# Non-local attention on eight cores: 22 instead of 18 probability tiles added on GpSimd, the rest summed in one round of TensorE column groups

**Profiler page.** The page is one execution under the profiler, slowest core; times in us unless marked ns, Lnnn a source line. Parts: engine busy times, 40 slices in busy tenths (PEclk is TensorE's granted clock), DMA queues, the critical chain, the costliest instruction groups (busy, mean ns, idle before and its releaser), DMA issues. The chain is left out here.

```text
span 839.1 us, 16250 instructions; the slowest of 8 cores (824.9 to 839.1 us)
## 1 busy us (share of the span) xinstructions
PE 678.8 (81%) x6720; PEld 358.1 (43%) x6720; DVE 542.3 (65%) x865; ACT 339.5 (40%) x725; POOL 284.8 (34%) x188
## 2 busy tenths in 40 slices
PE   8999999999998887999774667788867778873476
PEld 3443333333335666766532443233334323323455
DVE  3366656656547777899928554865694586488525
ACT  2234444444444448566313334145414325612113
POOL 5027665665683003899810000140041040012200
PEclk8589999999999899999986877979999979997579
DMA  3210000000000000000000000000000000000001
GB/s 66 63 20 2 2 1 1 1 2 1 1 1 1 2 2 2 3 2 4 3 1 1 0 1 1 0 2 1 0 1 1 0 1 0 1 0 1 2 2 41
DMA packets 14498, 4.92 MB, mean 6 GB/s; under 512 B 12632, under 2 KB 14425, under 8 KB 14425
## 3 DMA queue, kind: packets, MB, share of 16 engines
q1 hardware_dynamic: 13981, 3.67, 2.1%
q10 hardware_dynamic: 444, 0.21, 0.1%
HBM read 3.07 MB, written 0.80 MB: 5 GB/s over the span
## 5 line engine op out<-in xcount | busy, mean ns | idle before, releaser
L388 DVE TENSOR_REDUCE nl_part<-nl_banks 112x1 f32<-112x448 f32 x196 | 111.5, 617 | 80.7 <-PE nl_banks L213 80.1
L453 POOL TENSOR_TENSOR nl_added<-nl_added,nl_probs 128x448 f32<-128x448 f32 x112 | 127.1, 1135 | 49.2 <-DVE nl_nmax_cols L402 23.1
L362 ACT ACTIVATE nl_probs<-nl_banks 128x448 f32<-128x448 f32 (+1 forms) x175 | 85.8, 541 | 91.3 <-PE nl_banks L263 91.1
L213 PE MATMUL nl_banks<-nl_phi,nl_theta 32*112 32x448 f32 x392 | 111.5, 638 | 1.5 <-DVE nl_part L388 1.5
L1519 POOL TENSOR_TENSOR nodes<-tokens,gat_rows 128x896 f32<-128x896 f32 x8 | 16.7, 2082 | 257.0 <-DVE tokens L1601 257.0
L254 PE MATMUL nl_banks<-nl_theta,nl_phi 32*128 32x448 f32 (+1 forms) x350 | 90.3, 570 | 0.0
L964 POOL TENSOR_TENSOR nodes<-tri_area,tri_v2s 128x1792 f32<-128x1792 f32 x20 | 79.8, 4029 | 16.3 <-ACT tri_area L802 9.4
L964 DVE TENSOR_TENSOR tri_area<-tri_area,tri_banks 128x1792 f32<-128x1792 f32 x36 | 71.1, 2013 | 3.4 <-ACT tri_banks L868 3.2
L1319 PE MATMUL gat_banks<-gat_gather,nodes 128*64 128x98 f32 (+1 forms) x448 | 48.5, 370 | 28.4 <-POOL nodes L1524 14.3
L1319 PEld LDWEIGHTS gat_banks<-gat_gather,nodes 128*64 128x64 f32 x448 | 29.8, 168 | 56.1 <-issue 28.6
L1331 PE MATMUL gat_banks<-gat_xg,gat_wqk 128*128 128x480 f32 (+2 forms) x80 | 44.5, 646 | 11.4 <-DVE gat_xg L1550 11.4
(11 more groups left out here) (236 smaller groups left out, 1214.6 us busy)
## 6 DMA issues: line engine op xcount, KB each, us to landing
out_dram<-fft_Y SPq DMA_DIRECT2D x8, 98.0 KB
gat_wvp<-in_graph_wvp_dram SPq DMA_DIRECT2D x2, 192.0 KB
nl_x_in<-in_x_dram SPq DMA_DIRECT2D x1, 320.0 KB
nl_x_in<-in_x_dram SPq DMA_DIRECT2D x1, 304.0 KB
nl_x_in<-in_x_dram SPq DMA_DIRECT2D x2, 128.0 KB, 4.0
gat_wqk<-in_graph_wqk_dram SPq DMA_DIRECT2D x1, 256.0 KB
fft_tab<-in_dft_dram SPq DMA_DIRECT2D x1, 146.0 KB, 2.7
tri_wo<-in_L_conv_Wo_dram SPq DMA_DIRECT2D x8, 8.0 KB
```

The lines of the kernel that those rows point to most:

```text
L213: mm = pe.matmul(bank[0:TT, 0:NQ], projected[THETA][r:r + D, q:q + TT], projected[PHI][r:r + D, kc * NQ:(kc + 1) * NQ], start=True, stop=True)
L362: act.activation(probs[0:KT[m], i % PROBS, :], ps[0:KT[m], S_BANKS[i % 4], 0:NQ], ACT.Exp).then_inc(probs_ready, 1)
L388: dve.tensor_reduce(part[:, t, kc:kc + 1], ps[0:TT, BANK[n], 0:NQ], AX.X, ALU.max).then_inc(dve_out, 1)
L453: pool.tensor_tensor(to, probs[:, tile_of(c, 0) % PROBS, :] if m == 1 else to, probs[:, tile_of(c, m) % PROBS, :], ALU.add).then_inc(adds_ ...
```

**Starting point.**

| | before |
|---|---|
| time, median of three runs | 836.24 us (835.5 to 842.26) |
| profiled execution: time, span | 840.95 us, 839.1 us (core 3, the slowest) |
| spans of the other cores | 824.9 to 836.9 us |
| TensorE busy in the span | 678.8 us (81%) |
| VectorE, ScalarE, GpSimd busy | 542.3, 339.5, 284.8 us |
| TensorE busy from 54 to 258 us (seven chunks) | 201.0 us of 204.0 |
| GpSimd's adds (line 453) | 119 adds, each 1.13 us |

**Reference program.**

```python
xf = x.reshape(b, n, c)                                   # n = 3136 positions
theta = jnp.einsum('bnc,cd->bnd', xf, w_theta) + b_theta  # d = 32
phi = jnp.einsum('bnc,cd->bnd', xf, w_phi) + b_phi
g = jnp.einsum('bnc,cd->bnd', xf, w_g) + b_g
f = jax.nn.softmax(jnp.einsum('bnd,bmd->bnm', theta, phi), axis=-1)
y = jnp.einsum('bnm,bmd->bnd', f, g)
out = jnp.einsum('bnd,do->bno', y, w_out) + b_out
return x + out.reshape(b, h, w, -1)
```

**Modification.** GpSimd adds 22 of a chunk's 25 tiles (18 before). The job `Z` then has four operands, the sum and three tiles, one for each column group, where it had eight. The 25th tile is taken over all 128 partitions: the rows of `g` and of a second set of ones that belong to no key are zero. In `values` the 25th tile's queries are split into four parts of 112 (`TT`), one for each column group. The memsets of `ones` and `g` for this are on VectorE, at the start.

```diff
--- before.py
+++ after.py
@@ -82,7 +82,7 @@
 
     QUADS = (NK + 3) // 4
     quad = lambda q: range(4 * q, min(4 * q + 4, NK))
-    ADDED = 18
+    ADDED = 22
 
     RESTS = 15
     PROBS = 12
@@ -144,7 +144,7 @@
         g = sb("g", [P, NK, D])
         part, nmax, left = sb("part", [TT, PER, QC]), sb("nmax", [TT, PER]), sb("left", [TT, 2, PER])
         nmax_cols = sb("nmax_cols", [TT, PER, 2, D], BF16)
-        probs, added, ones = sb("probs", [P, PROBS, NQ]), sb("added", [P, 2, NQ]), sb("ones", [P, D])
+        probs, added, ones = sb("probs", [P, PROBS, NQ]), sb("added", [P, 2, NQ]), sb("ones", [P, 2, D])
         warm = sb("warm", [P, 512], BF16)
         y, ysum = sb("y", [P, 2, PER * 2, ROW]), sb("ysum", [P, 2, PER * 2, ROW])
         rec = sb("rec", [P, NT])
@@ -156,12 +156,12 @@
         x_first, x_rest = sem("x_first"), sem("x_rest")
         side_mm, act_out, dve_out = sem("side_mm"), sem("act_out"), sem("dve_out")
         nmax_step, nmax_ready = sem("nmax_step"), sem("nmax_ready")
-        adds_done = sem("adds_done")
+        adds_done, ones_set = sem("adds_done"), sem("ones_set")
         score_mm, probs_ready, pv_done = sem("score_mm"), sem("probs_ready"), sem("pv_done")
         y_ready, rec_ready, out_ready = sem("y_ready"), sem("rec_ready"), sem("out_ready")
         out_of = {"act": act_out, "dve": dve_out}
         block = ctx.enter_context(nc.Block())
-        CLEARED = 5
+        CLEARED = 6
         WARMING, WARM_AT_P, WARM_AT_R = 10, 3, 6
 
         @block.sync
@@ -227,10 +227,10 @@
                 if what == "Z":
                     pe.wait_ge(probs_ready, tile_of(m, NK - 1) + 1)
                     pe.wait_ge(adds_done, adds_of(m, ADDED - 1))
-                    summed = [(P, added[:, m % 2, :])] + [(KT[t], probs[0:KT[t], tile_of(m, t) % PROBS, :]) for t in range(ADDED, NK)]
-                    for k, (rows, tile) in enumerate(summed):
-                        r = 32 * (k % 4)
-                        mm = pe.matmul(bank[r:r + D, 0:NQ], ones[0:rows, :], tile, start=(k < 4), stop=(k + 4 >= len(summed)))
+
+                    summed = [(0, added[:, m % 2, :])] + [(int(t == NK - 1), probs[:, tile_of(m, t) % PROBS, :]) for t in range(ADDED, NK)]
+                    for k, (short, tile) in enumerate(summed):
+                        mm = pe.matmul(bank[32 * k:32 * k + D, 0:NQ], ones[:, short, :], tile, start=True, stop=True)
                 mm.then_inc(side_mm, 1)
 
             def at_of(c, m):
@@ -271,8 +271,16 @@
                     free(Y_BANK)
                 if c and q == 0:
                     pe.wait_ge(y_ready, c)
-                for k, m in enumerate(tiles):
-                    mm = pe.matmul(ps[32 * k:32 * k + D, Y_BANK, 0:NQ], g[0:KT[m], m, :], probs[0:KT[m], tile_of(c, m) % PROBS, :], start=(q == 0), stop=(m + 4 >= NK))
+                if len(tiles) == 1:
+
+                    pe.wait_ge(cleared, CLEARED)
+                    m = tiles[0]
+                    for k in range(4):
+                        qs = slice(TT * k, TT * k + TT)
+                        mm = pe.matmul(ps[32 * k:32 * k + D, Y_BANK, qs], g[:, m, :], probs[:, tile_of(c, m) % PROBS, qs], start=False, stop=True)
+                else:
+                    for k, m in enumerate(tiles):
+                        mm = pe.matmul(ps[32 * k:32 * k + D, Y_BANK, 0:NQ], g[:, m, :], probs[:, tile_of(c, m) % PROBS, :], start=(q == 0), stop=False)
                 mm.then_inc(pv_done, 1)
 
 
@@ -375,7 +383,10 @@
             dve.memset(nmax_cols[:, :, :, :], 0.0).then_inc(cleared, 1)
             dve.memset(y[:, :, :, :], 1.0).then_inc(cleared, 1)
             dve.memset(ysum[:, :, :, :], 1.0).then_inc(cleared, 1)
-            dve.memset(ones[:, :], 1.0).then_inc(cleared, 1)
+            dve.memset(ones[:, :, :], 1.0).then_inc(ones_set, 1)
+            dve.wait_ge(ones_set, 1)
+            dve.memset(ones[KT[-1]:, 1, :], 0.0).then_inc(cleared, 1)
+            dve.memset(g[KT[-1]:, NK - 1, :], 0.0).then_inc(cleared, 1)
             dve.wait_ge(cleared, CLEARED)
             dve.wait_ge(ident_in, 16)
             dve.tensor_copy(ident_b[:, :], ident[:, :]).then_inc(ident_b_made, 1)
```

**Outcome.** The edit cost 2.5% of the run time.

The changed kernel takes 859.08 us in the median of four runs (857.63 to 867.55), against 839.25 us before: a ratio of 1.0248, 95% interval 1.0191 to 1.0305, some 20 us. Some executions of any of these kernels, such as one of 892.24 us of the kernel before, run slower on the cores of one die whatever the change; the ratios leave them out and the medians do not, so that the two differ a little.

What follows compares the result with a forecast made beforehand. TensorE was taken to bound the seven chunks. A 5.2 us later last Z, less 1 us gained over the first five chunks, made 4 us slower; 1 us for a lower clock was added, giving 841.5 us, range 832 to 849.

Steps and rivals of the forecast that it cites:

- The work that the change takes off TensorE: In each of seven chunks, Z loses some 1.6 us and the 25th tile 0.5 us; alone, that gives back 15 us.
- Seven late adds of GpSimd taking 8.7 us and a stand of 1.9 us ahead of each Z: Late adds start at 165.66 and end at 174.4; Z would come at 172.5, so TensorE waits about 1.9 us.
- a chunk 0.2 us shorter: In the first five chunks, TensorE's wait leaves a net gain of only 0.2 us a chunk, 1 us over the five.
- The last chunk set by GpSimd's 21 adds of 27 us, and 5.2 us late for it: Last chunk: 21 adds begin at 235.1, end near 261.8; Z ends at 262.6, 5.2 us later, and the triangle stage waits.
- a TensorE standing for seven microseconds may start the next stage at a lower clock, which I put at 1 us: After TensorE's wait in the last chunk, the next stage may start at a lower clock, costing 1 us.
- The way out to 822 us: GpSimd keeps up because late adds start earlier than assumed; the 15 us come through. Faster by over 1%: chance 0.1.

**Why the prediction was wrong.**

The main cause of the 20 us is TensorE's clock, in the last chunk above all. GpSimd's last add for the sixth chunk ends 4.04 us after TensorE needs it, TensorE stands, its granted clock falls from 2.4 to 1.2 GHz, and the last chunk runs at 1.2 GHz to its end: 37.9 us instead of 23.1 on all eight cores. With that stand alone filled with matmuls of zeros the clock stayed at 1.00 and the last chunk took 27.9 us. With a stand of 2.9 us alone put into a kernel that has none, the time went from a ratio of 0.9884 (0.982 to 0.9949) to 1.0118 (1.0012 to 1.0223), each against the kernel before, and in the profiled execution four cores of eight took 39.4 us for that chunk and four 23.3 to 23.8.

From the first Z to the triangle stage the median core takes 23.6 us more than before, 203.2 us. Filling the sixth stand takes 10.0 of them away (193.2 us), filling the five shorter ones ahead of it as well another 8.0 (185.2 us). These 18.0 us are the clock's. The 5.6 us that are left are those of GpSimd's longer work, less what TensorE is spared; the forecast had 5.3 in all (841.5 us on 836.24). In the kernel's time these fillings did not show as clearly, 852.91 us (ratio 1.0108, 0.999 to 1.0226) and 858.08 us (1.0118, 0.9999 to 1.0237): with all of them, one core of the profiled execution came to its first Z 15 us behind the median and set the time.

Point by point:

- The work that the change takes off TensorE, Z down from 2.50 to about 0.9 us and the 25th tile to 0.4: right, 0.89 and 0.40 us. Padding and split alone, with 18 adds, gain 1.2% (ratio 0.9884, interval 0.982 to 0.9949).
- Seven late adds of GpSimd taking 8.7 us and a stand of 1.9 us ahead of each Z: right, 8.77 and 2.04 us.
- From that, a chunk 0.2 us shorter: right only while the clock holds. With these stands filled a chunk took 29.96 us, 0.4 less than the 30.34 before; as the change has them, with the clock falling at some of them, 31.55. The sum had every chunk at the upper level.
- The last chunk set by GpSimd's 21 adds of 27 us, and 5.2 us late for it: the mechanism is there, but it did not set the end. (The forecast's own 27 us on top of 235.1 are 262.1, not 261.8; that is 0.3 us of the sum.) In the changed kernel the last Z waits for nothing, since TensorE at half its clock is slower than GpSimd. Only with the sixth stand filled did the chain come through: the last chunk took 27.9 us, 4.7 more than before, behind a stand of 6.9 us.
- The step that failed: "a TensorE standing for seven microseconds may start the next stage at a lower clock, which I put at 1 us". This is the only place where the sum counts the clock, and the stand meant there, ahead of the last Z, did not even come about. The stands ahead of the first five Z were counted at their length alone, that of 4.04 us ahead of the last chunk not at all. Beyond their length the six together cost 18.0 us, 10.0 of them in the last chunk. What was missed is that a lost clock need not come back with the work that follows: in the changed kernel the last chunk stayed at 0.50 on all eight cores, and behind the stand of 2.9 us on four of eight, though the same chunk held 1.00 when it began at it. Eighteen full-width matmuls of zeros behind the stand of 4 us did bring it back, and the chunk then took 27.0 us. The chunks ahead of it have the maxima's matmuls beside the tiles, the last one has none; whether that makes the difference between the chunks was not tried.
- The way out to 822 us, GpSimd keeping up: not by an earlier start of the late adds. With the hold on the late adds taken away they did keep up, and the kernel took 866.5 us (ratio 1.0253): VectorE's casts in the chain of the maxima went from 185 to 1035 ns beside GpSimd's adds, TensorE waited for what came behind them (0.89 us on core 0), and a chunk took 34.5 us at the median where it took 30.34 before.

The page "TensorE: Matmul & The Clock Gate" of the Trainium skill, section "What's actually happening", says that the throttled state is the default and that activity releases it. The falls behind the stands agree. The release by activity agrees with the burst of 18 matmuls, but not with the last chunk of the changed kernel: on core 4 TensorE was busy 10.00 of 10.00 us in three stretches running, at 0.50. There the measurement decides: the busy share of the profile does not say whether the clock will come back.

The page "SBUF — State Buffer" of the Trainium skill, section "Who interferes with whom", says that VectorE in a mode that takes both ports, which a cast can enter, and GpSimd shut each other out for a whole instruction. The cast of 1035 ns beside adds of 1130 ns agrees; that this cast runs in such a mode no run here shows by itself.

**What to carry to other kernels.**

Moving work off a busy TensorE to another engine pays only as far as that engine's last result still comes before TensorE asks for it; read that from the time at which the late work can start, not from the engine's busy share. When a change makes TensorE stand, price the clock as well as the stand: look at which work comes next, and in the trace at the granted clock and at the duration of one known matmul before and after, since the busy share looks the same at either level. And where eight cores count by the slowest, a loss that strikes only some of them is paid in full.

**What the runs showed of the hardware.**

- A stand of 2.0 us cost a chunk 1.6 us beyond its own length on average (31.55 us, and 29.96 with the stands filled). Behind one of 4.0 us the last chunk took 10.0 us more than with the stand filled (37.9 and 27.9 us). One of 2.9 us cost four cores 16 us more than the four others in the same execution.
- Matmuls of zeros in a stand kept the granted clock at 1.00: 18 of 128 x 512 (bf16) took 4.06 us, and the wait behind them was over when they were.
- A cast of 112 x 8 elements on VectorE took 1035 ns instead of 185 while GpSimd was adding tiles of 128 x 448. TensorE then waited 0.89 us for VectorE's next result, and its granted clock was 0.50 from 110 to 115 us.
